# Engine queues of a three-layer attention kernel: fixed time slots against a merge of streams by readiness

### Which function is being tuned?

```python
# conv
weight = jnp.einsum('bct,bcs->bts', q * scale, k * scale)
weight = jax.nn.softmax(weight.astype(jnp.float32), axis=-1).astype(weight.dtype)
a = jnp.einsum('bts,bcs->bct', weight, v)
...
# attn
scores = jnp.einsum('bhqd,bhkd->bhqk', q, k) / jnp.sqrt(jnp.float32(Dh))
causal = jnp.triu(jnp.ones((N, N), dtype=bool), k=1)
scores = jnp.where(causal, -jnp.inf, scores)
attn = jax.nn.softmax(scores, axis=-1)
...
# ffn (TOPK = 16)
logits = jnp.einsum('bmd,bpd->bmp', qd * scale, kd)
_, idx = lax.top_k(logits, TOPK)
k_sel = gather(k, idx)
v_sel = gather(v, idx)
attn = jax.nn.softmax(jnp.einsum('bmd,bmkd->bmk', q * scale, k_sel), axis=-1)
out = jnp.einsum('bmk,bmkd->bmd', attn, v_sel)
...
x = _L0_conv_ref(x, ...)
t = _to_tokens(x)
t = t + _L1_attn_ref(_ln_t(t), ...)
t = t + _L1_ffn_ref(_ln_t(t), ...)
```

### What does the change do?

The slots remain as nominal times, but no longer set the order. The pieces of each engine are split into streams (blocks, exponentials, values, tiles of ffn heads, tiles of the others, selection passes, maxima, prologues, ...), each in an order of its own. `merge` walks through an assumed run of the kernel: from a table of durations (`LASTS`, `LATE`, `length`) and of what each piece needs, it computes when the first piece of every stream could start, and appends to an engine's list the piece with the smallest start plus 0.05 us for each slot of its nominal time. The score buffer of a tile is the one that comes free first in this walk. The semaphore counts of tiles and maxima follow the new order (`FILLED`, `MAXED`, `NEGATED`).

`ORDER` has 30 heads in front of the first ffn head in place of 34, and four in place of six groups with two attn heads to one ffn head; the window of the first selection is 24 slots in place of 32. `PAIRS` is False, so value products stay one group for each tile. `copy`, `halve` and `fold` appear in the tables, but `order_passes` makes no such piece. The instructions themselves are the same.

```diff
@@ -28,6 +28,9 @@
 OW = T // GROUPS
 RING = 4
 STACKS = 6
+MASKS = 16
+COPIES = 2
+COPIED = (0,)
...
-ORDER = ["conv"] * 14 + ["attn"] * 8 + ["conv"] * 12 + ['ffn', 'attn', 'attn', 'conv'] * 6 + ["ffn", "attn", "conv"] * 60
+ORDER = ["conv"] * 14 + ["attn"] * 8 + ["conv"] * 8 + ["ffn", "attn", "attn", "conv"] * 4 + ["ffn", "attn", "conv"] * 60
 LAG = 2
 AHEAD = 10
 FETCH = 5
-FIRST_WINDOW = 32
+FIRST_WINDOW = 24
...
-def by_slot(items):
-
-    out = {}
-    for item in sorted(items, key=lambda i: (i[0], i[1])):
-        out.setdefault(int(item[0] // 1), []).append(item[1:])
-    return out
...
+ITEMS = {
+    "pe": [(s + 0.1 + 0.3 * n, "block", HEAD[s // TILES], s % TILES, n)
+           for s in range(TILES * N) for n in range(len(halves(HEAD[s // TILES].kind, s % TILES)))]
+    + [(fill, "tile", HEAD[g], u, 0) for (g, u), (_, _, fill) in PLANNED.items()]
     + [(s + LAG + 0.8, "values", HEAD[s // TILES], s % TILES, 0) for s in range(TILES * N)]
     + [(turn_step(b.g) + 0.95, "turn", b, 0, 0) for b in HEAD]
-    + [(max_step(b.g) + 0.95, "max_rows", b, 0, 0) for b in HEAD]
-    + STEPS["pe"])
-SCALAR_ORDER = by_slot(
-    [(s + 0.35 + 0.3 * n, "exps", HEAD[s // TILES], s % TILES, n)
-     for s in range(TILES * N) for n in range(len(halves(HEAD[s // TILES].kind, s % TILES)))]
-    + [(mask_time(b, u), "mask", b, u, 0) for b in F_HEADS for u in range(TILES)]
+    + [(max_step(b.g) + 0.95, "max_rows", b, 0, 0) for b in HEAD],
+    "act": [(s + 0.35 + 0.3 * n, "exps", HEAD[s // TILES], s % TILES, n)
+            for s in range(TILES * N) for n in range(len(halves(HEAD[s // TILES].kind, s % TILES)))]
+    + [(PASS_AT[b.g, "d", u][1] + 0.2, "mask", b, u, 0) for b in F_HEADS for u in range(TILES)]
+    + [(begin, name, b, u, 0) for begin, _, b, name, u in PASSES if name == "copy"]
     + [(TILES * (b.g + 1) + LAG - 1 + 0.85, "head_done", b, 0, 0) for b in HEAD]
     + [(turn_step(b.g) + READ, "rows_out", b, 0, 0) for b in HEAD]
-    + [(max_step(b.g) + READ, "maxrow", b, 0, 0) for b in HEAD]
-    + STEPS["act"])
-VECTOR_ORDER = by_slot(
-    [(begin, name, b, u, 0) for begin, _, b, name, u in PASSES if name != "negate"]
-    + STEPS["dve"])
-POOL_ORDER = by_slot(
-    [(turn_step(b.g) + READ + 0.05, "invert", b, 0, 0) for b in HEAD]
+    + [(max_step(b.g) + READ, "maxrow", b, 0, 0) for b in HEAD],
+    "dve": [(begin, name, b, u, 0) for begin, _, b, name, u in PASSES if name not in ("negate", "copy")],
+    "pool": [(turn_step(b.g) + READ + 0.05, "invert", b, 0, 0) for b in HEAD]
     + [(turn_step(b.g) + READ + 0.1, "normalise", b, 0, 0) for b in HEAD]
     + [(begin, name, b, u, 0) for begin, _, b, name, u in PASSES if name == "negate"]
-    + STEPS["pool"])
-SYNC_ORDER = by_slot([(s, "fetch", b, 0, 0) for s in LOADS for b in LOADS[s]] + STEPS["sp"])
+    + [(begin + 0.6, "halve", b, u, 0) for begin, _, b, name, u in PASSES if name == "copy"],
+    "sp": [(s, "fetch", b, 0, 0) for s in LOADS for b in LOADS[s]]
+    + [(16 * (i - 1), "load", i, 0, 0) for i in range(1, IMAGES)],
+}
+LASTS = {
...
+    "a": 1.22, "b": 1.29, "c": 1.22, "d": 1.29, "fold": 0.9, "channel_moments": 1.9, "group_variance": 0.5, "group_scale": 0.5,
+    "invert": 1.65, "normalise": 0.45, "negate": 1.3, "halve": 2.6, "residual_added": 1.27, "convolve_others": 4.3,
...
+EAGER = 0.05
+PAIRS = False
...
+def merge():
+
+    streams = {}
+    for engine, items in ITEMS.items():
+        for item in items + STEPS[engine]:
+            at, name, of, u, n = item
+            stream = name
+            if name in "abcd":
+                stream = "passes"
+            elif name in ("max", "fold"):
+                stream = "maxima"
+            elif name in ("invert", "normalise"):
+                stream = "normalise"
+            elif name in ("tile", "negate"):
+                stream = name, of.kind == "ffn"
+            elif isinstance(of, Chain):
+                stream = "epilogue" if name in ("transpose_mix", "mix_out", "project", "residual", "residual_added", "store") else "prologue"
+            streams.setdefault(engine, {}).setdefault(stream, []).append(item)
+    lists = {e: [sorted(v, key=lambda i: (i[2].g, i[3]) if i[1] in ("tile", "fetch", "negate", "max") else (i[0], i[1]))
+                 for v in streams[e].values()] for e in streams}
+    place = {e: [0] * len(lists[e]) for e in lists}
+    free = dict.fromkeys(lists, 0.0)
+    done, order = {}, {e: [] for e in lists}
+    buffers, buffer_of, out = [("start", None), ("start", None)], {}, {}
+    prologue_order = sorted(PROLOGUES.values(), key=lambda c: c.order)
+    emptied = [None]
+    done["start"] = 0.0
...
+        if name == "tile":
+            at = min((done.get(k, 1e9), i) for i, (k, _) in enumerate(buffers))
+            return [key("fetch", of, 0), buffers[at[1]][0]]
+        if name == "block":
+            out = [key("maxrow", of, 0), key("fetch", of, 0)] if not u and not n else []
+            if of.kind == "ffn" and not u and not n:
+                out += [key("mask", of, i) for i in range(TILES)]
+            e = of.exps + exps_before(of.kind, u) + n
+            return out + ([EXPS[e - 2]] if e >= 2 else [])
...
+        if name == "b":
+            i = TILES * of.rank + u - 2
+            return [key("a", of, u)] + ([key("mask", F_HEADS[i // TILES], i % TILES)] if i >= 0 else [])
...
+    def length(name, of, u, n):
+        if name == "block":
+            return 0.22 if of.kind == "conv" else 0.44 if of.kind == "ffn" else 0.26 - 0.05 * (u % 4) * (n == 0)
+        if name == "exps":
+            return 0.57 if of.kind != "attn" or (u < 4 and n) else 0.2 + 0.09 * (4 - u % 4)
+        if name == "tile":
+            return 0.45 if of.kind != "attn" else 0.15 + 0.05 * u
+        if name == "values":
+            return 0.54 if of.kind != "attn" else 0.14 + 0.04 * (TILES - u)
+        if name == "max":
+            return 1.15 if of.kind == "conv" else 0.08 + 0.143 * (u + 1)
+        return LASTS[name]
+
+    def start(engine, item):
+        at, name, of, u, n = item
+        t = free[engine]
+        if name in EMPTIED_BY and emptied[0] is not None:
+            if emptied[0] not in done:
+                return None
+            t = max(t, done[emptied[0]] + 0.06)
+        for k in needs(name, of, u, n):
+            if k not in done:
+                return None
+            t = max(t, done[k] + 0.06)
+        return t
+
+    left = sum(len(v) for lists_ in lists.values() for v in lists_)
+    choice = {}
+    while left:
+        best = None
+        for e in lists:
+            for i, stream in enumerate(lists[e]):
+                if place[e][i] < len(stream):
+                    item = stream[place[e][i]]
+                    t = start(e, item)
+                    if t is not None:
+                        score = (t + EAGER * item[0], t)
+                        if e not in choice or score < choice[e][0]:
+                            choice[e] = (score, i, item, t)
+        assert choice, [(e, lists[e][i][place[e][i]][1:2]) for e in lists for i in range(len(lists[e])) if place[e][i] < len(lists[e][i])]
+        e = min(choice, key=lambda e: choice[e][3])
+        _, i, item, t = choice[e]
+        choice.clear()
+        at, name, of, u, n = item
+        place[e][i] += 1
+        left -= 1
+        free[e] = t + length(name, of, u, n)
+        k = key(name, of, u, n)
+        done[k] = free[e] + LATE.get(name, 0.0)
+        order[e].append(item[1:])
+        if name in EMPTIED_BY:
+            emptied[0] = key(EMPTIED_BY[name], of, u)
+        if name == "tile":
+            b = min((done.get(k, 1e9), i) for i, (k, _) in enumerate(buffers))[1]
+            out[of.g, u] = (b, buffers[b][1])
+            user = "b" if of.kind == "ffn" else "copy" if (of.g, u) in COPY_NUMBER else "max"
+            buffers[b] = (key(user, of, u), (of, u))
+    return order, out, free

+ORDERS, BUFFER, _ = merge()
+TENSOR_ORDER, SCALAR_ORDER, VECTOR_ORDER, POOL_ORDER, SYNC_ORDER = (ORDERS[e] for e in ("pe", "act", "dve", "pool", "sp"))
...
+FILLED = ordinals(TENSOR_ORDER, ("tile",))
+MAXED = ordinals(VECTOR_ORDER, ("max",))
+COPY = ordinals(SCALAR_ORDER, ("copy",))
+FOLD = ordinals(VECTOR_ORDER, ("fold",))
+NEGATED = {g: n - 1 for (g, _), n in ordinals(POOL_ORDER, ("negate",)).items()}
...
-                dve.wait_ge(x_ready, i + 1)
+                dve.wait_ge(x_ready, FILLED[b.g, u])
...
-            for s in range(FIRST, LAST):
-                for name, of, u, _ in VECTOR_ORDER.get(s, []):
-                    jobs[name](of, u)
+            for name, of, u, _ in VECTOR_ORDER:
+                jobs[name](of, u)
...
-                n, old, _ = BUFFER[b.g, u]
+                n, old = BUFFER[b.g, u]
                 dst, ready = score[n], f_ready if b.kind == "ffn" else x_ready
                 if old is not None:
                     other, tile = old
                     if other.kind == "ffn":
                         pe.wait_ge(f_used, TILES * other.rank + tile + 1)
```

(168 more changed lines are left out.)

60 lines of the change are left out of this document (23 added, 37 removed).

### What does the profiler show before the change?

How to read it: one execution, slowest core, us unless ns; L and a number is a source line. 1 busy time by engine, 2 the same in 40 slices (tenths; PEclk the granted TensorE clock), 3 DMA queues, 4 the chain that set the end, 5 groups by cost and what they waited for, 6 DMA issues and landing times. The chain is left out here.

```text
span 3825.3 us, 67730 instructions
## 1 busy us (share of the span) xinstructions
PE 3209.8 (84%) x26260; PEld 1361.3 (36%) x26260; DVE 3375.8 (88%) x4183; ACT 2544.8 (67%) x4385; POOL 903.9 (24%) x1198
## 2 busy tenths in 40 slices
PE   6999988888998889888898889888887877776776
PEld 2334333333443334333343333333343433332332
DVE  4746577887999899989999899998999999999996
ACT  4876867666776767767676766767675756564544
POOL 1242433113131312222132312223121311120101
PEclk9999999898999999999999899999999889786667
DMA  2321121101020101201011100101010100000000
GB/s 84 93 94 33 67 83 67 42 26 50 26 89 26 59 22 40 75 22 58 19 60 63 46 26 22 66 21 54 26 47 31 51 17 27 13 17 34 23 1 6
DMA packets 76302, 165.00 MB, mean 43 GB/s; under 512 B 8912, under 2 KB 9168, under 8 KB 75984
## 3 DMA queue, kind: packets, MB, share of 16 engines
q1 hardware_dynamic: 75264, 159.42, 12.4%
q10 hardware_dynamic: 720, 1.25, 0.1%
HBM read 80.94 MB, written 79.69 MB: 42 GB/s over the span
## 5 line engine op out<-in xcount | busy, mean ns | idle before, releaser
L731 ACT ACTIVATE p_exp<-score_t 128x512 f32<-128x512 f32 (+3 forms) x2816 | 1503.9, 570 | 713.1 <-PE score_t L994 467.5
L879 DVE TENSOR_REDUCE rowmax<-score 128x1 f32<-128x1024 f32 (+7 forms) x1024 | 1001.0, 980 | 323.8 <-PE score L962 216.9
L962 PE MATMUL score<-kstack,qstack 96*128 96x512 bf16 (+3 forms) x2816 | 891.3, 393 | 458.6 <-DVE picked L890 242.4
L988 PE MATMUL score_t<-qstack,kstack 98*128 98x512 bf16 (+3 forms) x2816 | 1061.3, 394 | 65.8 <-ACT p_exp L731 55.2
L1007 PE MATMUL o_acc<-p_exp,v 128*17 128x256 f32 (+4 forms) x12288 | 931.1, 378 | 0.3
L635 POOL TENSOR_TENSOR inv_sum<-rows,neg_one 128x8 f32<-128x8 f32 x192 | 318.1, 1657 | 1619.5 <-ACT rows L754 1619.5
L883 DVE MAX8 best<-score 128x8 f32<-128x1024 f32 x512 | 625.6, 1222 | 31.9 <-PE score L962 31.0
L894 DVE MAX8 next_best<-picked 128x8 f32<-128x1024 f32 x512 | 621.5, 1214 | 0.0
L890 DVE MATCH_REPLACE8 picked<-best,score 128x1024 f32<-128x1024 f32 x512 | 620.7, 1212 | 0.6 <-issue 0.6
L898 DVE MATCH_REPLACE8 picked<-next_best,picked 128x1024 f32<-128x1024 f32 x512 | 618.0, 1207 | 0.0
L736 ACT ACTIVATE unpicked<-picked 128x1024 bf16<-128x1024 f32 x512 | 541.4, 1057 | 77.2 <-DVE picked L898 75.0
(11 more groups left out here) (98 smaller groups left out, 1963.3 us busy)
## 6 DMA issues: line engine op xcount, KB each, us to landing
qstack<-q_rows SPq DMA_DIRECT2D x192, 192.0 KB, 2.7
kstack<-k_rows SPq DMA_DIRECT2D x192, 192.0 KB, 3.3
q_rows<-qparts SPq DMA_DIRECT2D x24, 768.0 KB, 3.5
k_rows<-kparts SPq DMA_DIRECT2D x24, 768.0 KB, 3.3
q_rows<-qparts SPq DMA_DIRECT2D x24, 512.0 KB, 4.5
k_rows<-kparts SPq DMA_DIRECT2D x24, 512.0 KB, 4.2
q_rows<-qparts SPq DMA_DIRECT2D x24, 256.0 KB, 5.0
k_rows<-kparts SPq DMA_DIRECT2D x24, 256.0 KB, 4.8
```

What stands on the lines that cost most here:

```text
L731: nc.scalar.activation(p_exp[:, s % RING, half * HALF + lo:(half + 1) * HALF], score_t[:, u % 2, lo:HALF], ACT.Exp, scale=SCALE[b.kind]).t ...
L879: nc.vector.reduce_max(rowmax[:, b.rank % 4, u:u + 1], flat[BUFFER[b.g, u][0]][:, 0:w], AX_X).then_inc(x_used, 1)
L962: ins = nc.tensor.matmul(dst[:, half, 0:w], q, kstack[0:ROWS, to, half * HALF:half * HALF + w], start=True, stop=not masked)
L988: ins = nc.tensor.matmul(dst[:, lo:HALF], k, qstack[0:ROWS_M, to, half * HALF + lo:(half + 1) * HALF], start=True, stop=not (diagonal or b ...
```

### What were the times without the change?

| what | value |
|---|---|
| time, median of 3 (lowest to highest) | 3827.96 us (3826.96 to 3830.05) |
| the profiled execution: time, span | 3827.13 us, 3825.3 us |
| mean granted TensorE clock | 0.912 |
| TensorE busy | 3209.8 us (84%) |
| VectorE busy | 3375.8 us (88%) |
| ScalarE busy | 2544.8 us (67%) |
| GpSimd busy | 903.9 us (24%) |

### What was expected?

VectorE was taken to bound the kernel, so only its idle time could fall: 75 us mid-kernel plus 16 us at the start, less 20 us for new waits, 71 us off 3828 gives 3757 us, 8 times in 10 between 3690 and 3835 us.

### Did it help?

New time over old: 0.9906, so faster.

| | time before | time after | ratio |
|---|---|---|---|
| median (lowest to highest) | 3827.46 us (3822.75 to 3830.05) | 3791.51 us (3785.01 to 3795.39) | 0.9906, 95% interval 0.9888 to 0.9923 |
| profiled execution: time, span | 3827.13 us, 3825.3 us | 3789.72 us, 3787.8 us | |

A forecast was written before the change was run, and what follows sets the result against it.

The forecast's parts named there:

- The bound: Whole kernel from about 700 us: VectorE bounds it, 3375.8 us of work in 3825.3 us; only its idle time can fall.
- The step that failed: VectorE between 700 and 3000 us: an order by readiness gives back half of its 150 us idle time, 75 us.
- The waits that the prediction quoted for this stage: 700 to 3000 us: VectorE waits 46.0, 42.2, 26.7 us for TensorE's scores, 42.3 us for ScalarE's mask.
- The 241.9 us before score tiles: 700 to 3000 us: time TensorE stands before score tiles until VectorE has freed a buffer.
- The 20 us set aside for new waits from wrong durations: Whole kernel: 20 us set against the 91 us of gains, for new waits where the merge's assumed durations are wrong.
- The start: Up to 600 us, VectorE 62% busy: first selection, at 513.5 us, moves ahead 24 slots, 52 us, which gives 16 us.
- The end: 3400 to 3600 us: VectorE's passes stand back to back, 197.55 us of 200, so nothing is to be had.
- The way to the other side: 700 to 3000 us: late-freed tile buffers hold TensorE's strict queue, VectorE loses 50 us, start gains nothing: 3878 us; slower 0.17.
- TensorE's busy share: 700 to 3000 us: fixed-order queues block each other while TensorE is only 86% busy, so a readiness order can gain.

### Why was the prediction right in direction and twice too large?

**The bound was right.** VectorE's busy time was 3375.8 us before and 3378.5 us after, so in this change only its idle time could move the kernel. (A better order can shorten the busy time a little too: it is 3361.6 us in the kernel whose walk has the right sums.) The Trainium skill, "Perfetto Trace Analysis", section "Optimization Strategy", says to look for the gaps on the most contended engine within a regime and for what releases them; that is how the 40.7 us divide here: 47.4 us gained up to 700 us, 15.7 us between 700 and 3000 us, 23.0 us lost between 3000 and 3600 us, 0.6 us behind.

**The step that failed: the merge gives back half of the 150.6 us that VectorE idled between 700 and 3000 us, 75 us.** It gave 15.7 us. The waits of the maxima fell from 83.5 to 26.1 us and those for the mask from 36.2 to 3.6 us, but the wait of the find pass for its score tile grew from 26.7 to 102.4 us. The prediction took "what is ready first" as true on the chip. It is true in the merge's own walk, the run that it assumes to make the order, which gives TensorE 2649 us of work where the trace shows 3179.5 us, and VectorE 3553 us where it shows 3378.5 us. In that walk VectorE idles for 0.4 us in this stage; on the chip it idles for 134.9 us. TensorE gets to a tile later and VectorE needs it earlier than planned: the 124 score tiles that the find pass waited for started 231.7 us, added up, after their buffers were free, while TensorE executed what stood ahead of them in its queue: blocks (the transposed scores for ScalarE, 113.8 us), products with the values (68.5 us) and other pieces (40.0 us). **With the walk's durations scaled by 1.2 and 0.95, so that both sums are those of the trace, the same instructions took 3668.5 us in place of 3791.5 us**, and VectorE idled for 69.3 us in this stretch in place of 134.9 us. That is 81.3 us less than before the change, about the half that was forecast: an order by readiness can give it, if its durations are right. The wrong durations are the main reason why the change gave only 36 us.

The waits that the prediction quoted for this stage were of other windows. VectorE's 46.0, 42.2, 26.7 and 42.3 us reach from 700 us to the end and add up to more than the 150.6 us; up to 3000 us they are 41.3, 42.2, 26.7 and 36.2 us. The 241.9 us before score tiles are those of TensorE's weight loads up to 3500 us; its matmuls idled for 237.1 us before tiles up to 3000 us, and row maxima ended 134.5 us of that. The forecast does not hang on these figures.

**The 20 us set aside for new waits from wrong durations were mis-sized.** The reason was named and priced at 20 us; against the kernel with scaled durations it was 123 us. The prediction had the assumed durations in the diff and the busy times on the page, and did not set one against the other. Assumed: a find pass of 1.22 us. That is the profiled duration, but passes without a wait between them start closer together than that, as the timeline of VectorE in the kernel after shows:

```profile
2017.19 1.22 DVE L1096 MAX8 best<-score 128x8 f32<-128x1024 f32 x1
2018.33 0.80 DVE L1092 TENSOR_REDUCE rowmax<-score 128x1 f32<-128x640 f32 x1
```

The find pass of 1.22 us is followed by the next instruction after 1.14 us. For TensorE it is the opposite: the pieces were assumed shorter in sum than its busy time.

**The start was under-sized.** Forecast were 16 us, from a selection that begins 52 us earlier. It began 66.6 us earlier, and VectorE's idle time up to 700 us fell by 47.4 us. The fewer heads are not the reason: with the merge, but the old 34 heads in front and the old window, it fell by 38.7 us already, and the kernel took 3799.9 us. The prediction credited the start to the earlier selection alone and left out that the merge orders the first 700 us too, where VectorE had most of its idle time. That the total came to half of the forecast is partly luck: the start gave 31 us more than its term, which hid part of the shortfall of 59 us in the stage behind it.

**The end was taken as fixed, and was not.** "Nothing is to be had there" was right, but 23.0 us could be lost: between 3000 and 3600 us the drop pass now waits 24.1 us for ScalarE's mask. With the scaled durations this wait is 1.5 us:

```profile
DVE picked L1103 <- ACT unpicked L952: 1.5, 2, 0.8
```

**The way to the other side**, a loss of 50 us, named the right mechanism, a strict TensorE queue packed by assumed durations, but with the wrong piece in front. It expected tiles whose buffers come free late to hold up blocks. Before tiles TensorE idled less than in the kernel before (83.3 us in place of 237.1 us from 700 to 3000 us). It was blocks and values that held up tiles. Most of them were being executed; in only 47 of the 124 waits had TensorE stood idle before a block ahead of the tile.

**TensorE's busy share.** The prediction took 86% busy between 700 and 3000 us as room for a better order. The room was there: with the scaled durations the share is 88% and the time 3668.5 us. On this the Trainium skill, "Perfetto Trace Analysis", section "Identifying the Most-Contended Engine", says that the busy share of matmuls is not a good measure of how close TensorE is to its roofline, because pipelined instructions look smaller in the trace. Here the trace agrees that busy times of matmuls do not add up: with the mask's matmuls left out, in the same order, a group that is busy for 436.8 us was gone, TensorE's busy time fell by 147.7 us and the time by 96 us.

**Left open.** The share of the fewer heads and the shorter window: the kernel with them took 3791.5 us, without them 3799.9 us, and the intervals of the two ratios (0.9888 to 0.9923, 0.9916 to 0.9952) overlap. In the fixed slots the shorter window alone cost 5 us. That only the ratio of the two engines' durations counts is argued, not shown: scaling TensorE's alone gave 3683.1 us, VectorE's alone 3711.3 us. No run made the durations worse, so how far the time scatters from one order to another is not known; the two orders made with the unscaled durations took 3791.5 and 3799.9 us, the three with scaled ones 3668.5 to 3711.3 us. TensorE's granted clock moved too: between 700 and 3000 us it was 0.94 before, 0.92 with the change and 0.95 with both durations scaled. It is not the main cause, since with TensorE's durations alone scaled it was 0.93 and with the mask's matmuls left out 0.89, both below the kernel before, and VectorE idled for 76.4 and 82.2 us instead of 150.6 us. Its share in the 123 us is open.

### What carries over to other kernels?

Queues that are merged offline by readiness are only as good as their assumed durations: before trusting such a merge, add up what it assumes for each engine and compare with the busy time of each engine in a trace. Here 17% too little for TensorE and 5% too much for VectorE cost 123 us of 3791 us. For an engine that runs instructions back to back, take the distance between two starts, not the profiled duration. Compare the idle time of the bottleneck in the assumed run with that in the trace, too (0.4 us against 134.9 us here). In the queue of the engine that serves the bottleneck, look for pieces for the bottleneck that stand behind work for another engine after their buffer is free.

### What was unexpected of the hardware?

VectorE's instructions overlap in the profile: a find pass is shown for 1.22 us, and the next instruction starts 1.14 us after the pass started. Added up, the row maxima and the four selection passes make 1000.5 + 627.3 + 621.5 + 622.3 + 618.5 = 3490.1 us, more than the engine's whole busy time of 3378.5 us, which counts an overlap once. So a sum of durations overstates what the engine needs, here by about 0.08 us for each instruction of 1.2 us.
